# The down stage of a quantised gated FFN, with one activation scale per row in place of one for the whole tensor

## The diff under test

The activation scale g of the down stage is taken per row (the row's own maximum) instead of once for the tensor, so that a tile needs only its own maxima. With it:
- the spreading of the maximum, the identity transposes around it, TensorE's own turning and the small parts are gone; all tiles go by halves, and all turning is by DMA
- the quantisation of tiles 0 and 1 is placed between the last unit's silu and h steps, in each engine's order
- the rounding constant is one Abs pass of ScalarE from the scaled values, its floor an operand (max) of VectorE's two rounding passes; VectorE's bit-mask pass (L1881) is gone
- the buffers move: the second turned tile has an area of its own, the rounding constant lies behind the weight buffers; reordered gate and up weights, for an index that is not in order, are gathered by rows as well

Row scales change the computed values a little. The core of the diff:

```diff
-            for b in range(3):
-                pe.wait_ge(piece_turned[b], turns_before(b, UNITS_D) * 16)
-            keep_busy(12, 2)
-            pe.wait_ge(part_max, 2)
-            spread_max(gmx[:, 1:2], tb[3][:, 0:P]).then_inc(all_max, 1)
-            keep_busy(38, 2)
-            turn_h(0)
-            for n, (t, ks) in enumerate(H_PARTS):
...
+            for t in range(NT):
+                if t == 0:
+                    pe.wait_ge(h_done, (NU + 1) * NT - 2)
+                elif t == 1:
+                    pe.wait_ge(h_done, (NU + 1) * NT)
+                else:
+                    pe.wait_ge(y_out, t - 1)
+                for g, ks in enumerate(HALF):
+                    pe.wait_ge(h_turned[g], 16 * (t + 1))
+                    for hf in range(2):
+                        last = down(t % 2, hf, ks)
+                        if g == 1:
+                            last.then_inc(y_done, 1)
...
+            def row_scales(t):
+                i = t % 2
+                dve.wait_ge(hmax_done, unit_tile(UNITS_D, t) + 1)
+                mx, r, coef = hm[:, t, :], hr[:, t, :], h_coef[:, i, :]
+                dve.tensor_scalar(coef, mx, H_SMALL, 1.0 / FP8_MAX, ALU.max, ALU.mult)
+                step(dve.tensor_reduce(r[:, 0:1], mx, AX_X, ALU.max))
+                step(dve.tensor_scalar(r[:, 1:2], r[:, 0:1], 1.0 / GDIV, TINY, ALU.mult, ALU.max))
+                dve.reciprocal(coef, coef)
+                step(dve.reciprocal(r[:, 2:3], r[:, 1:2]))
...
             def start_half(n):
...
-                dve.tensor_scalar(mg.bitcast(I32), v.bitcast(I32), 0x7F800000, 0x00400000, ALU.bitwise_and, ALU.bitwise_or).then_inc(magic_made, 1)
...
-                step(dve.scalar_tensor_tensor(out=v, in0=mg, scalar=MAGIC_FLOOR, in1=v, op0=ALU.add, op1=ALU.add))
-                step(dve.scalar_tensor_tensor(out=v, in0=mg, scalar=MAGIC_FLOOR, in1=v, op0=ALU.add, op1=ALU.subtract))
+                step(dve.scalar_tensor_tensor(out=v, in0=mg, scalar=MAGIC_FLOOR, in1=v, op0=ALU.max, op1=ALU.add))
+                step(dve.scalar_tensor_tensor(out=v, in0=mg, scalar=MAGIC_FLOOR, in1=v, op0=ALU.max, op1=ALU.subtract))
...
# VectorE's new order
+            last_h(0)
+            last_h(1)
+            row_scales(0)
+            last_h(2)
+            row_scales(1)
+            keep_h_outliers(0)
+            start_half(0)
+            last_h(3)
+            end_half(0)
+            start_half(1)
+            lo_h(0)
+            last_h(4)
+            end_half(1)
+            keep_h_outliers(1)
+            start_half(2)
+            lo_h(1)
+            last_h(5)
+            end_half(2)
+            start_half(3)
+            lo_h(2)
+            last_h(6)
+            end_half(3)
+            lo_h(3)
+            last_h(7)
+            for t in range(2, NT):
+                row_scales(t)
+                keep_h_outliers(t)
+                start_half(2 * t)
+                end_half(2 * t)
+                finish(t - 2)
+                start_half(2 * t + 1)
+                lo_h(2 * t)
+                end_half(2 * t + 1)
+                lo_h(2 * t + 1)
...
# ScalarE's new pass
+                act.activation(mgh[:, 0:cs.stop - cs.start], h_in[:, n // 2 % 2, cs], ACT.Abs, scale=V_ABS).then_inc(magic_made, 1)
```

More of the change, by code:

```diff
@@ L30 @@
 DH = DK // 2
-H_CUTS = ((0, 3, 7, 11, 15, 19, DK), (0, 5, DH, 16, DK)) + ((0, DH, DK),) * (NT - 2)
-H_PARTS = [(t, slice(a, b)) for t, cuts in enumerate(H_CUTS) for a, b in zip(cuts, cuts[1:])]
-PE_PARTS = 2
+HALF = (slice(0, DH), slice(DH, DK))
 WARM = 14
-HALVES = sum(1 for t, ks in H_PARTS if t < 2)
 H_SMALL = 1e-20
@@ L46 @@
 MAGIC_FLOOR = 1.5 * V_UP * 2.0**-6
+V_ABS = V_UP - 1.0
 FP8_MAX = 448.0
@@ L83, in gated_block @@
         x1_d = dram("x1_d", [NT, P, H])
-        h_d = dram("h_d", [2, ROWS, I])
+        h_d = dram("h_d", [ROWS, I])
         xg_d = dram("xg_d", [P, NT, H])
@@ L87, in gated_block @@
         wu_g = dram("wu_g", [I, H])
+        wg_r = dram("wg_r", [I, H])
+        wu_r = dram("wu_r", [I, H])
         wd_g = dram("wd_g", [H, I])
@@ L106, in gated_block @@
         ring = mid[:, 8192:16384].bitcast(F16).rearrange("p (s v k n) -> p s v k n", s=2, v=2, k=KT)
[L107 to L110, removed]
+        o = 8192
+        amT = [mid[:, at:at + DK * P].bitcast(F16).rearrange("p (k r) -> p k r", r=P) for at in (o, 0)]
+        o += DK * P
         h_scale = mid[:, o:o + 2 * NBH].rearrange("p (s b) -> p s b", s=2)
-        o = 8192
+        o += 2 * NBH
         h_coef = mid[:, o:o + 2 * NBH].rearrange("p (s b) -> p s b", s=2)
-        o += 2 * NBH
+        o = DK * P
         x1_t = mid[:, o:o + 2 * H].rearrange("p (s h) -> p s h", s=2)
-        wbuf = sb("wbuf", [P, 4, H], F32)
+        wbuf_all = sb("wbuf_all", [P, 4 * H + TAIL], F32)
+        wbuf = wbuf_all[:, 0:4 * H].rearrange("p (b h) -> p b h", b=4)
         h_in = sb("h_in", [P, 2, HPAD], F32)
@@ L130, in gated_block @@
         p_ring = big[:, 0:KT * 2 * PW].bitcast(F16).rearrange("p (v k n) -> p v k n", v=2, k=KT)
-        nat_h = wbuf[:, :, :].rearrange("p b h -> p (b h)")[:, 0:HPAD].bitcast(F16)
+        nat_h = wbuf_all[:, 0:HPAD].bitcast(F16)
+        mgh = wbuf_all[:, HPAD - TAIL:HPAD - TAIL + DH * P]
         silu = sb("silu", [P, 2, UW], F32)
@@ L168, in gated_block @@
         gs = sb("gs", [P, 8], F32)
+        hr = sb("hr", [P, NT, 6], F32)
         ro_h = sb("ro_h", [P, 2, SELECT], F32)
@@ L236, in gated_block @@
         a_started = sem("a_started")
-        turned = sem("turned")
-        hi_done = sem("hi_done")
-        lo_done = sem("lo_done")
         nat_hi = sem("nat_hi")
@@ L262, in gated_block @@
         magic_made = sem("magic_made")
-        magic_floor = sem("magic_floor")
+        h_started = sem("h_started")
         nat_h_hi = sem("nat_h_hi")
         nat_h_lo = sem("nat_h_lo")
-        part_turned = [sem(f"part_turned{n}") for n in range(HALVES)]
         h_turned = [sem(f"h_turned{g}") for g in range(2)]
@@ L301, in unit_tile @@
             return u * NT + (2 * NT + s)
[L303 to L309, removed]
         def part_at(v, ks):
@@ L323, in turned_part @@
             a, b = part_at(v, ks)
-            return amT[:, i, a:b, :]
+            return amT[i][:, a:b, :]
         def lo_blocks(ks):
@@ L334, in turned_both @@
         def turned_both(i, ks):
[L336 removed]
+            return amT[i][:, part_at(0, ks)[0]:part_at(1, ks)[0] + lo_blocks(ks), :]
         def loads_before(b, u):
@@ L402, in column, with row @@
                 return lambda c: ap[:, bass.ds(c, 1)]
+            def row(ap):
+                return lambda c: ap[bass.ds(c, 1), :]
             with sp.If(in_moved > 0):
                 gather(ri_in, H, [(column(w_gate), column(wg_g)), (column(w_up), column(wu_g))], 0)
+                sp.sem_clear(gather_step)
+                gather(ri_mid, I, [(row(wg_g), row(wg_r))], 0)
+                sp.sem_clear(gather_step)
+                gather(ri_mid, I, [(row(wu_g), row(wu_r))], 0)
             with sp.If(mid_moved > 0):
@@ L410, in load_w @@
             def load_w(b, which, row, rows, col=0, cols=H, at=0):
-                plain, moved = ((w_gate, wg_g), (w_up, wu_g), (w_down, wd_g))[which]
+                plain, moved = ((w_gate, wg_r), (w_up, wu_r), (w_down, wd_g))[which]
                 for cond, src in ((0, plain), (1, moved)):
@@ L476, in store_h @@
                 sp.sem_inc(turn, 1)
-                sp.dma_start(h_d[0, t * P:(t + 1) * P, bass.ds(col, cols)], h_out[:, half, 0:cols]).then_inc(h_stored[half], 16)
+                sp.dma_start(h_d[t * P:(t + 1) * P, bass.ds(col, cols)], h_out[:, half, 0:cols]).then_inc(h_stored[half], 16)
             def store_open(m):
@@ L609, in _, with store_last, turn_half @@
             unit(UNITS_D - 1, 1, False)
-            for s in range(NT):
+            def store_last(s):
                 store_h(unit_tile(UNITS_D, s), s % 2, s, (UNITS_D + 1) * UW, UW)
[L612 to L620, removed]
-                    sp.wait_ge(mm_done, NU * NT)
[L623 to L646, removed]
+            def turn_half(t, g):
+                i = t % 2
+                if t == 0 and g == 0:
+                    sp.wait_ge(mm_done, NU * NT)
+                elif t == 1 and g == 0:
+                    sp.wait_ge(mm_done, (NU + 1) * NT)
+                elif g == 0:
                     sp.wait_ge(y_done, 2 * (t - 1))
-                sp.wait_ge(nat_h_lo, part_of(t, g * DH) - PE_PARTS + 1)
-                ks = H_PARTS[part_of(t, g * DH)][1]
-                sp.dma_start_transpose(turned_both(i, ks), nat_both(ks)).then_inc(h_turned[g], 16)
+                sp.wait_ge(nat_h_lo, 2 * t + (g + 1))
+                sp.dma_start_transpose(turned_both(i, HALF[g]), nat_both(HALF[g])).then_inc(h_turned[g], 16)
             def store_out(t, i):
@@ L655, in store_out @@
                 sp.dma_start(out_d[t], x1_t[:, i, :]).then_inc(out_stored[i], 16)
[L657 to L663, removed]
+            store_last(0)
+            store_last(1)
```

(216 more changed lines are left out.)

20 lines of the change are left out of this document (2 added, 18 removed).

## The program it belongs to

```
h = silu(gate) * up                          # 1024 rows x 2752
g  = max(max(|h|) / (448*6), 1e-8)           # one number for the whole of h
hr = (h / g)[:, reorder]                     # the index is 0..2751 here
per block of 16:  s = max(max|block| / 448, 1e-8);  q = fp8(block / s) * s
the last 128 columns: q1 = quantised, q2 = quantised (column - q1)
y = concat(normal, q1, q2) @ Wd.T * g
out = x1 + tanh(g_ffn) * y
```

## Where the time went without the edit

| what | value |
|---|---|
| median of 3 runs | 846.26 us |
| span of the profiled execution | 842.2 us |
| TensorE matmuls busy | 741.1 us (88%) |
| VectorE busy | 582.8 us (69%) |
| ScalarE busy | 323.3 us (38%) |
| gate/up matmuls L1309, 128x512 | 1920, 415.1 us |
| down matmuls L1369 | 1040, 226.7 us, idle before 10.6 us, of which 9.5 us released by the DMA that turns h |
| chain of waits, shares | PE 73%, DVE 10%, ACT 6%, DMA 5% |
| VectorE busy from 700 to 720 us | 19.30 of 20.00 us |
| TensorE busy from 700 to 720 us | 20.00 of 20.00 us |

### One profiled run, no edit

The page is one execution under the profiler, slowest core; times in us unless marked ns, Lnnn a source line. Parts: engine busy times, 40 slices in busy tenths (PEclk is TensorE's granted clock), DMA queues, the critical chain, the costliest instruction groups (busy, mean ns, idle before and its releaser), DMA issues.

```text
span 842.2 us, 10540 instructions
## 1 busy us (share of the span) xinstructions
PE 741.1 (88%) x3531; PEld 340.5 (40%) x3531; DVE 582.8 (69%) x988; ACT 323.3 (38%) x402; POOL 344.9 (41%) x206
## 2 busy tenths in 40 slices
PE   0699103999999999999999999999898799999998
PEld 0134002555444444444444444444543344444443
DVE  4678779994475757575757566622799999989810
ACT  2799972445152525252525353500221222212100
POOL 1535766769384847584848485800000000000000
PEclk9999655999999999999999999999999999999999
DMA  8910597339698898988888897824144575664420
GB/s 306 326 67 1 155 282 150 77 62 212 145 184 207 186 186 186 207 182 209 184 204 188 199 199 185 185 57 183 39 104 68 160 181 142 170 142 114 105 58 26
DMA packets 227221, 131.12 MB, mean 156 GB/s; under 512 B 200048, under 2 KB 211312, under 8 KB 226160
## 3 DMA queue, kind: packets, MB, share of 16 engines
q1 hardware_dynamic: 227184, 130.66, 63.9%
HBM read 61.88 MB, written 19.66 MB: 97 GB/s over the span
## 4 chain that ended last, share of the span: by engine, by line
PE 73%; DVE 10%; ACT 6%; DMA 5%; POOL 3%; issue 2%; SPq 1%; DVEq 0%; ACTq 0%
PE acc L1309 48%; PE acc L1369 23%; DMA big<-in_ctx_dram 2%; DMA mid<-wbuf 1%; POOL big L738 1%; DVE big L1593 1%; ACT big L866 1%; PE acc L1245 1%; POOL big L749 1%; POOL h_in L744 1%; ACT big L874 1%; ACT hm L903 1%; DVE h_in L1879 1%; DMA wbuf<-in_L_ffn_w_up_dram 1%; DVE h_in L1889 1%
## 5 line engine op out<-in xcount | busy, mean ns | idle before, releaser
L1309 PE MATMUL acc<-mid 128*128 128x512 f16 x1920 | 415.1, 379 | 0.0
L1309 PEld LDWEIGHTS acc<-mid 128*128 128x128 f16 x1920 | 187.9, 98 | 226.1
L1369 PE MATMUL acc<-big,mid 128*128 128x512 f16 x1040 | 226.7, 381 | 10.6 <-DMA mid<-wbuf 9.5
L1369 PEld LDWEIGHTS acc<-big,mid 128*128 128x128 f16 x1040 | 101.8, 98 | 135.0 <-issue 7.3
L828 POOL TENSOR_TENSOR h_in<-wbuf,h_in 128x1024 f16<-128x1024 f32 (+1 forms) x56 | 114.4, 2043 | 98.4 <-ACT h_in L1142 98.3
L718 POOL TENSOR_TENSOR wbuf<-wbuf,w_inv 128x1024 f32<-128x1024 f32 (+1 forms) x67 | 125.1, 1873 | 38.8 <-DVE w_inv L1500 38.8
L1616 DVE SCALAR_TENSOR_TENSOR h_out<-acc,gs,silu 128x256 f32<-128x256 f32 (+1 forms) x88 | 41.6, 473 | 120.4 <-ACT silu L975 92.1
L1494 DVE TENSOR_REDUCE tb<-wbuf 128x64 f32<-128x1024 f32 (+1 forms) x67 | 78.9, 1177 | 46.0 <-DMA wbuf<-in_L_ffn_w_gate_dram 20.9
L925 ACT ACTIVATE wbuf<-wbuf 128x1024 f32<-128x1024 f32 (+1 forms) x67 | 68.0, 1016 | 80.4 <-POOL wbuf L718 79.7
L1142 ACT ACTIVATE h_in<-wbuf 128x1024 f16<-128x1024 f32 (+1 forms) x56 | 56.9, 1016 | 104.0 <-DVE wbuf L1506 104.0
L975 ACT ACTIVATE silu<-acc,gs 128x256 f32<-128x256 f32 (+1 forms) x88 | 40.1, 456 | 68.3 <-PE acc L1309 67.8
(11 more groups left out here) (173 smaller groups left out, 601.8 us busy)
## 6 DMA issues: line engine op xcount, KB each, us to landing
h_in<-h_d SPq DMA_DIRECT2D x8, 1376.0 KB, 7.2
wbuf<-in_L_ffn_w_gate_dram SPq DMA_DIRECT2D x21, 512.0 KB, 4.2
wbuf<-in_L_ffn_w_up_dram SPq DMA_DIRECT2D x21, 512.0 KB, 4.2
h_d<-h_out SPq DMA_DIRECT2D x80, 128.0 KB, 3.4
big<-in_ctx_dram SPq DMA_DIRECT2D x16, 512.0 KB, 9.3
wbuf<-in_L_ffn_w_down_dram SPq DMA_DIRECT2D x16, 512.0 KB, 4.4
big<-in_x_dram SPq DMA_DIRECT2D x8, 512.0 KB, 6.9
x_d<-big SPq DMA_DIRECT2D x8, 512.0 KB, 4.7
```

Of the source, the lines that this page charges most:

```text
L1309: last = pe.matmul(acc[m % 4][:, 0:cols], left[:, k, s * P:(s + 1) * P], w[:, right, k, 0:cols], start=(k == 0 and left is a_hi and right ...
L1369: last = pe.matmul(acc[2 * i + hf][:], left[:, k - ks.start, :], right[:, k, hf * MW:(hf + 1) * MW], start=(k == 0 and left is hi and righ ...
```

## Measured

Faster: a run takes 1.7% less time than it did.

The changed kernel takes 831.13 us (median of 4 runs, 830.32 to 833.02) against 846.42 us for the kernel before in the same comparison: ratio 0.983, interval 0.9813 to 0.9847, that is 13.0 to 15.8 us less. The profiled execution is the longest of the four (833.02 us, span 831.2 us); the one before has a span of 842.2 us.

What follows compares the result with a forecast made beforehand. TensorE was taken to bound both stages, starving behind VectorE around the change of stage. Gains of 3.5 (gap) + 9.5 (waits) + 1 (own turning) = 14 us gave 832 us, range 825 to 841.

Steps and rivals of the forecast that it cites:

- TensorE's own turning: Behind the first down matmuls: TensorE's own turning of h should go with the waits, winning 1 us.
- The gap ahead of the first down matmul: At the change of stage: of 8.9 us without product, 3.5 are won; tile 5's accumulator, freed behind three halves, holds it.
- the forecast's own moment, 598 us: At the change of stage: the first down matmul was put near 598 us, after 601.9 us before.
- The 9.5 us of waits for turned halves: TensorE's down-stage waits, 9.5 us with a short one near 613 us, should go because tile 0 covers tile 1.
- The clock's dip: TensorE's granted clock behind the last wait, costing about 1.7 us: moves into the new gap, taken as unchanged.
- A tile on VectorE: Later down stage: less 0.89 us a half, plus about 1.3 and 2.5 us a tile: near 28 us, like TensorE's.
- the forecast's way to a slower kernel: VectorE takes 30 us a tile, TensorE starves in six tiles, first product at 605: 850 us; chance of slower 0.12.

## Looking back

### Why the prediction was right

The forecast was 832 us, from 14 us less; measured were 831.13 us, 15.3 us less in the medians, and 13.9 us less in the traces from the last gate/up matmul on.

The main cause: TensorE no longer starves at the change from the gate/up to the down product, because the first tile of h is quantised, and its first half turned, by about the time the last unit ends (596.2 us). Row scales allow that, since a tile no longer needs the maximum over all of h. With only this order undone, the quantisation starting behind the last unit, TensorE stood 18.3 us there and the kernel took 845.15 us against 844.70 us before the change: nothing was left of the gain. With only VectorE's mask pass put back (and ScalarE's floor pass for its Abs), it took 834.91 us and kept most of it, 10.4 of the 13.9 us. The share of the overlap is not one number: with only that arithmetic changed in the kernel before, in its old order and small parts, 8.0 of the 13.9 us were won, and the rest of the change then adds 5.9.

Step by step:

- The gap ahead of the first down matmul would shrink by 3.5 us, from 8.9 to some 5 us, held by an accumulator that the last unit's tile 5 frees behind three halves of quantisation. It shrank by 3.9 us, from 8.70 to 4.82 us; the forecast's own moment, 598 us, also gives 3.9, and its sum took a little less. The holder was named rightly: with tile 5's step moved ahead of two of those halves the gap vanished. That the moment came at 601 and not at 598 us is the opening of that execution, which ran 3 us later.
- The 9.5 us of waits for turned halves would go, since a tile's product covers the next tile's preparation. They went, all of them, and did not come back with the mask pass put back, so the cover is enough without the shorter sequence.
- TensorE's own turning would go, 1 us. In the trace before, its four transposes behind the first down matmuls lie in the 0.70 us from 604.01 to 604.71 us: a little less than forecast. With the 9.5 us of waits these are the 10.06 us won behind the first down matmul, to 0.1 us.
- The clock's dip was taken as unchanged, and this was mis-sized, but something not in the forecast made up for it. Before, TensorE's clock fell behind a wait of 4.91 us and the matmuls behind it stood at 0.43 us each for some 7 of them, about 1.5 us lost by their excess over 0.216 us. After, it fell behind the wait of 4.82 us and read 0.50 from 600 to 605 and 0.95 from 605 to 610 us: about 2.3 us lost, 0.8 more by this estimate. Yet all down matmuls together took 226.7 us before and 226.8 us after. Before, they ran in five stretches with waits or turns between, and each took some 0.16 us beyond 0.216 us a matmul (9 took 2.12 us, 33 took 7.29, 88 took 19.17); after, they run in one, which gives back about 0.6 us. That these two cancelled is luck.
- A tile on VectorE would come to near 28 us, like TensorE's, so that the later stage neither wins nor loses. Its outcome held: no later wait. The size missed: from tile 2 to 3 and from 3 to 4 VectorE took 26.6 us, then 27.1, and then ran at TensorE's 28.06. The terms were about right, and the tile that they were added to was too long: in the kernel before VectorE took 24.87 us a tile (its scaling pass of a first half began at 650.44, 675.31 and 700.18 us), and 24.87 less 1.8 of mask passes, plus 1.3 and 2.5 us, is 26.9. As VectorE waits for TensorE in the end, a miss of this size cost nothing. The start of a tile's first small pass after the change shows it:

```profile
622.21 0.24 DVE L1784 TENSOR_SCALAR mid<-hm 128x172 f32<-128x172 f32 x1
...
648.78 0.24 DVE L1784 TENSOR_SCALAR mid<-hm 128x172 f32<-128x172 f32 x1
...
675.35 0.24 DVE L1784 TENSOR_SCALAR mid<-hm 128x172 f32<-128x172 f32 x1
...
702.48 0.24 DVE L1784 TENSOR_SCALAR mid<-hm 128x172 f32<-128x172 f32 x1
...
730.54 0.25 DVE L1784 TENSOR_SCALAR mid<-hm 128x172 f32<-128x172 f32 x1
```

With the mask pass put back a tile took VectorE 28.5 us, more than TensorE's 28.06, and TensorE still never waited: VectorE was far enough ahead to lose half a microsecond in each of six tiles. So the forecast's way to a slower kernel, a tile of 30 us on VectorE, was not near: 3.4 us above what a tile took.

What the forecast did not see is that the arithmetic has a value of its own. With the Abs pass alone in the kernel before, the time was 835.86 us and TensorE's waits fell from 9.5 to 3.6 us: in the old order VectorE is behind TensorE up to the wait that ends at 668.87 us, and the mask passes until then lie on the way to the next turned part. In the new order the same pass is worth 3.0 us of the gap and 0.5 us of clock behind it, and no wait later.

### What to carry to other kernels

Before counting an engine's passes, ask whether its consumer can already be covered when they run: the same mask pass was worth 8 us in the order in which VectorE was late into the third tile, and 3.5 us where most of it ran under other matmuls. A reduction over the whole tensor between two matmul stages puts the preparation of the first operand behind it, 8.7 us here in small parts and 18.3 us by halves; if the scale can be local, start that preparation under the stage before, and then look at which small step, such as the release of an accumulator, was queued behind it. Changes that act on one stall are not to be added up; time each alone and both together.

### What the runs showed of the hardware

The loss of clock does not go by the length of the wait alone. Behind the wait of 18.3 us (the quantisation behind the last unit) the down matmuls took 227.25 us in all, behind 4.82 us 226.85 us: it cost the same to 0.4 us. In the kernel before, a wait of 3.41 us ahead of 635.73 us left the clock at 1.00 in the ten microseconds on either side, and one of 4.91 us ahead of 668.87 us was followed by 0.82 from 670 to 675 us:

```profile
635.73 28.23 PE L1369 MATMUL acc<-big,mid 128*128 128x512 f16 x130 [3.41 <-DMA mid<-wbuf]
...
668.87 21.43 PE L1369 MATMUL acc<-big,mid 128*128 128x512 f16 x92 [4.91 <-DMA mid<-wbuf]
```

With tile 5's step moved, a wait of 3.23 us was followed by 0.75 from 625 to 630 us, and in the opening of the changed kernel a wait of only 2.08 us by 0.51 from 189 to 192 us. In the down stages waits of 1.89 us and less left it at 1.00.

Turning a half of h by DMA took 5.1 us from issue to landing alone in its stretch, at some 215 GB/s, and 5.2 us behind a store; the issuing queue's own row reads 3.1 to 3.3 us, and taking that for the whole made two expectations 1 to 2 us short.

ScalarE went from Abs to silu at once: Abs started at 598.48 us and took 1.38 us, silu started at 599.76 us. The Trainium skill, "ScalarE: Activation LUTs", section "Table sets: the hidden batching unit", says that abs, relu and copy lie in every table set, so that no table is loaded between them; the trace agrees.
